# Softmax row sums of the node attention: eight full-width products spread over a unit, or eight 32-column products at its end

### What is the reference?

```python
def _mha(q, k, v, wq, wk, wv, wo):
    qh = (q @ wq).reshape(B, S, H, dh)          # H = 8, dh = 128
    kh = (k @ wk).reshape(B, S, H, dh)
    vh = (v @ wv).reshape(B, S, H, dh)
    scores = jnp.einsum('bqhd,bkhd->bhqk', qh, kh) / jnp.sqrt(dh)
    attn = jax.nn.softmax(scores, axis=-1)
    ctx = jnp.einsum('bhqk,bkhd->bqhd', attn, vh).reshape(B, S, d)
    return ctx @ wo
for c in range(6):
    q = ew[c, 0] * (nodes[in_q] @ We[eq] + be[eq])
    k = ew[c, 1] * (nodes[in_k] @ We[ek] + be[ek])
    v = ew[c, 2] * (nodes[in_v] @ We[ev] + be[ev])
    nodes[c] = act_w[c] * _mha(q, k, v, Wq[c], Wk[c], Wv[c], Wo[c]) + q
out = x + layernorm(first_attention) * silu(layernorm(nodes[5]))
```

### What does the change do?

In the six nodes, the eight row-sum products of a unit are no longer one per step. VectorE keeps a unit's eight pair sums in nine buffers (three old ones, and six in regions that are free then), and one step into the next unit TensorE does eight products together, each with a 32-column matrix of ones: pair sum j goes to partitions 32j to 32j+31 of `pL`, the second four accumulate on the first. `pL` then holds four different partial sums. VectorE splits it into a bf16 part and a bf16 remainder, and TensorE adds the four with two products with a 128 x 128 matrix of 1/32. Ln, Exp and `finish` move to later steps; the keys' length product moves from the context's spare bank to `pL`, and their squares in some units to step 3.

```diff
--- before.py
+++ after.py
@@ -90,6 +90,7 @@
     identb = e(nc.sbuf_tensor("identb", [128, 128], BF16))
     ones_sq = e(nc.sbuf_tensor("ones_sq", [128, 128], BF16))
     blk = e(nc.sbuf_tensor("blk", [128, 128], BF16))
+    part32 = e(nc.sbuf_tensor("part32", [128, 128], BF16))
     iscaled = blk
     beT = e(nc.sbuf_tensor("beT", [128, 160], F32))
     beTb = e(nc.sbuf_tensor("beTb", [128, 160], BF16))
@@ -125,6 +126,9 @@
 
     def wt(k, kc, c0, w):
         return wb[k][:, kc * 1024 + c0: kc * 1024 + c0 + w]
+
+
+    sum_hi, sum_lo = (lnt[:, j * 256:(j + 1) * 256].bitcast(BF16) for j in range(2))
 
     nodes = dag()
     XN, CTX = 2, 3
@@ -297,7 +301,9 @@
     exd = tally("exps")
     avm = tally("av")
     prd = tally("pair_sum")
-    lmm = tally("row_sum")
+    lmm = tally("row_sum_parts")
+    spd = tally("row_sum_split")
+    tmm = tally("row_sum")
     mkd = tally("masked")
     lnd = tally("recip")
     lnf = tally("row_ln")
@@ -321,7 +327,6 @@
             avm.mark(it)
             if tag != "l":
                 prd.mark(it)
-                lmm.mark(it)
             elif is_diag(*it):
                 mkd.mark(it)
         for i in range(2 if tag == "l" else 1):
@@ -332,6 +337,9 @@
         for u in units:
             lnf.mark(u)
             lnd.mark(u)
+            if tag != "l":
+                for t in (lmm, spd, tmm):
+                    t.mark(u)
             ctx.mark(u)
             if tag == "l":
                 for r in range(2):
@@ -462,6 +470,16 @@
         i = i % 3 if u[0] == "l" else i % 2
         return (qh[:, 0:QW], qh[:, QW:2 * QW], ksl[:, QW:2 * QW])[i]
 
+    def pair_slot(tag, i):
+
+        h, r = secs[tag][1][i][0][1], i % 9
+        if r < 3:
+            return prs[:, r * QW:(r + 1) * QW]
+        if r < 7:
+
+            return fch(CTX, 7, (r - 3) * QW, QW) if h < 7 else kh[:, (r - 3) * QW:(r - 2) * QW]
+        return fch(CTX, 6, (r - 7) * QW, QW) if h < 6 else bnc[:, (r - 7) * QW:(r - 6) * QW]
+
     def k_source(tag):
         return Bof[0] if tag == 0 else XN
 
@@ -483,6 +501,12 @@
                     ksl[:, (h % 2) * 1024 + kc * 128:(h % 2) * 1024 + kc * 128 + 128]
                 m = t.matmul(out, lhs, fch(k_source(tag), kc, qt * QW, QW), start=(kc == 0), stop=(kc == 7))
             return m
+
+        def row_total(u):
+
+            t.wait_ge(spd.sem, spd[u])
+            t.matmul(pL, part32[:, :], sum_hi, start=True, stop=False)
+            tmm.tell(t.matmul(pL, part32[:, :], sum_lo, start=False, stop=True), u)
 
         def norm_lhs(tag):
             return blk[:, :] if tag == "l" else ones_sq[:, :]
@@ -526,9 +550,11 @@
                         wait_tile(t, (sec, "T", k))
                         if first:
                             t.wait_ge(idv.sem, idv["rows"])
-                    if first and kind in ("y", "Z"):
-                        t.wait_ge(ctx.sem, ctx[secs[sec][0][-1]])
+                    if kind in ("y", "Z") and k % 4 == 0:
+                        t.wait_ge(ctx.sem, ctx[(sec, 7, k // 4)])
                     for kc in range(KC):
+                        if first and kind == "Z" and kc == 4:
+                            row_total(secs[sec][0][-1])
                         for g in range(2):
                             m = t.matmul(p[:, g * 512:(g + 1) * 512], fch(src, kc, k * 128, 128),
                                          wt(ww[0], kc, g * 512, 512), start=(kc == 0),
@@ -548,8 +574,10 @@
                     src = CTX if kind == "O" else (XN if nxt == 0 else Aof[nxt])
                     do, th = k // 2, k % 2
                     for kc in range(KC):
-                        if kind == "O" and first and kc == 7:
-                            t.wait_ge(ctx.sem, ctx[secs[sec][0][-1]])
+                        if first and kind == "O" and kc == 4:
+                            row_total(secs[sec][0][-1])
+                        if kind == "O" and k < 2 and kc == 7:
+                            t.wait_ge(ctx.sem, ctx[(sec, 7, 1 + 2 * k)])
                         if kind == "pq" and first and nxt > 0:
                             for j in range(2):
                                 wait_tile(t, (sec, "O", kc * 2 + j))
@@ -665,8 +693,6 @@
 
                         if ui >= 2:
                             t.wait_ge(ctx.sem, ctx[units[ui - 2]])
-                        for kb in makes_k(prev):
-                            t.wait_ge(knx.sem, knx[kb])
                         t.wait_ge(qnx.sem, qnx[u])
                     kc = 2 * p + r
                     m = t.matmul(pO[ui % 2], sl(Aof[tag], kc * 1024 + h * 128, 128), a[:, r * 512:(r + 1) * 512],
@@ -674,16 +700,20 @@
                 if r == 1:
                     avm.tell(m, seq[i])
 
-            def row_sums(i):
-                u, p = seq[i]
+            def row_sums(u):
+
+                i0 = seq.index((u, 0))
                 prev = before_unit(u)
-                t.wait_ge(prd.sem, prd[seq[i]])
-                if i == 0:
-                    wait_tile(t, last_in(sec, 3))
-                if p == 0 and prev is not None:
+                t.wait_ge(prd.sem, prd[(u, 7)])
+                if prev is not None:
                     t.wait_ge(lnf.sem, lnf[prev])
-                lmm.tell(t.matmul(pL, ones_sq[:, :], prs[:, (i % 3) * QW:(i % 3 + 1) * QW],
-                                  start=(p == 0), stop=(p == 7)), seq[i])
+                for kb in makes_k(u):
+                    t.wait_ge(knx.sem, knx[kb])
+                for half in range(2):
+                    for j in range(4):
+                        m = t.matmul(pL[32 * j:32 * j + 32, :], ones_sq[:, 0:32], pair_slot(tag, i0 + 4 * half + j),
+                                     start=(half == 0), stop=(half == 1), skip_group_check=True)
+                lmm.tell(m, u)
 
             def beside_last(i):
 
@@ -717,20 +747,18 @@
 
                 u, p = seq[i]
                 prev, nu = before_unit(u), after_unit(u)
-                bank = pO[(units.index(u) + 1) % 2]
                 if p == 5:
                     for kb in makes_k(u):
                         t.wait_ge(ksq.sem, ksq[kb])
                         if prev is not None:
-                            t.wait_ge(ctx.sem, ctx[prev])
-                        knm.tell(t.matmul(bank, norm_lhs(tag), sqb[:, QW:2 * QW], start=True, stop=True), kb)
+                            t.wait_ge(lnf.sem, lnf[prev])
+                        knm.tell(t.matmul(pL, norm_lhs(tag), sqb[:, QW:2 * QW], start=True, stop=True), kb)
                 if p == 7 and nu is not None:
                     t.wait_ge(qsq.sem, qsq[nu])
                     if prev is not None:
                         t.wait_ge(ctx.sem, ctx[prev])
-                    for kb in makes_k(u):
-                        t.wait_ge(knx.sem, knx[kb])
-                    qnm.tell(t.matmul(bank, norm_lhs(tag), sqb[:, 0:QW], start=True, stop=True), nu)
+                    qnm.tell(t.matmul(pO[(units.index(u) + 1) % 2], norm_lhs(tag), sqb[:, 0:QW],
+                                      start=True, stop=True), nu)
 
             def beside(i):
 
@@ -808,10 +836,12 @@
                         scores(i + 1)
                     if i < n:
                         norms(i)
-                    if i >= 2:
-                        row_sums(i - 2)
+                    if i >= 9 and i % 8 == 1:
+                        row_sums(seq[i - 2][0])
                     if i < n:
                         beside(i)
+                    if i >= 11 and i % 8 == 3:
+                        row_total(seq[i - 8][0])
 
         t.wait_ge(prm.sem, prm["abo"])
         t.wait_ge(idv.sem, idv["ident"])
@@ -903,10 +933,7 @@
                 s.wait_ge(ocp.sem, ocp[(u, 1)])
                 lnf.tell(s.activation(lnt[:, :], lnt[:, :], AF.Ln), u)
             else:
-                s.wait_ge(lmm.sem, lmm[(u, 7)])
-                prev = before_unit(u)
-                if prev is not None:
-                    s.wait_ge(ctx.sem, ctx[prev])
+                s.wait_ge(tmm.sem, tmm[u])
                 lnf.tell(s.activation(lnt[:, :], pL, AF.Ln), u)
 
         def row_exp(u):
@@ -942,9 +969,9 @@
                     sc = scal[:, 24 + tag:25 + tag]
                 exd.tell(s.activation(a, src, AF.Exp, bias=negM[:, ui % 3:ui % 3 + 1], scale=sc), (u, p))
                 prev = before_unit(u)
-                if prev is not None and p == (3 if tag == "l" else 1):
+                if prev is not None and p == (3 if tag == "l" else 4):
                     row_ln(prev)
-                if prev is not None and p == (3 if tag == "l" else 2):
+                if prev is not None and p == (3 if tag == "l" else 5):
                     row_exp(prev)
             row_ln(units[-1])
             row_exp(units[-1])
@@ -1040,7 +1067,7 @@
 
                     wait_tile(v, key)
                     if k == 0 and nxt in range(1, 6):
-                        v.wait_ge(lmm.sem, lmm[secs[nxt - 1][1][-1]])
+                        v.wait_ge(lmm.sem, lmm[secs[nxt - 1][0][-1]])
```

(30 more changed lines are left out.)

### What did one profiled run look like?

The page is one execution under the profiler, slowest core; times in us unless marked ns, Lnnn a source line. Parts: engine busy times, 40 slices in busy tenths (PEclk is TensorE's granted clock), DMA queues, the critical chain, the costliest instruction groups (busy, mean ns, idle before and its releaser), DMA issues.

```text
span 4560.3 us, 71140 instructions; the slowest of 8 cores (4542.0 to 4560.3 us)
## 1 busy us (share of the span) xinstructions
PE 4293.9 (94%) x19973; PEld 1837.4 (40%) x19973; DVE 2142.3 (47%) x4246; ACT 2565.5 (56%) x2614; POOL 205.1 (4%) x290
## 2 busy tenths in 40 slices
PE   7888899999999999999999999999999999999994
PEld 3222234444444444443443434444444444444432
DVE  4555541555414555334555235554245554255547
ACT  3677733677515678206777017676127784158875
POOL 1111200000000000000000000000000000000000
PEclk9899999999999999999999999999999999999997
DMA  6200144002161020443021360021240202300014
GB/s 141 32 1 1 19 79 59 14 15 43 40 93 30 14 47 6 111 58 48 14 46 23 93 89 20 15 43 22 59 76 15 44 17 59 86 6 6 6 33 157
DMA packets 190879, 202.87 MB, mean 44 GB/s; under 512 B 131910, under 2 KB 132086, under 8 KB 189944
## 3 DMA queue, kind: packets, MB, share of 16 engines
q0 software_dynamic: 45520, 91.24, 13.6%
q1 hardware_dynamic: 144768, 106.98, 8.8%
q10 hardware_dynamic: 232, 0.10, 0.0%
HBM read 234.98 MB, written 54.53 MB: 63 GB/s over the span
## 4 chain that ended last, share of the span: by engine, by line
PE 81%; DVE 6%; ACT 5%; issue 4%; DMA 2%; SPq 0%; POOL 0%; DVEq 0%; ACTq 0%; POOLq 0%
PE pt L557 13%; PE pt L632 13%; PE pt L672 12%; PE pt L533 10%; PE pt L476 8%; PE pt L484 7%; PE pt L685 6%; ACT att L943 5%; PE pt L777 3%; PE pt L564 2%; DVE stat L1235 2%; PE pt L660 2%; PE pt L626 1%; PE pt L733 1%; PE pt L726 1%
## 5 line engine op out<-in xcount | busy, mean ns | idle before, releaser
L943 ACT ACTIVATE att<-pt,negM,scal 128x1024 bf16<-128x1024 f32 x1536 | 1802.3, 1203 | 684.6 <-DVE negM L1131 330.1
L632 PE MATMUL pt<-qh,kh 128*128 128x512 bf16 x3072 | 913.8, 379 | 51.5 <-ACT att L943 39.2
L672 PE MATMUL pt<-att,slots 128*128 128x512 bf16 x3072 | 915.9, 379 | 14.5 <-issue 14.0
L1256 DVE TENSOR_TENSOR prs<-att 128x512 bf16<-128x512 bf16 x1536 | 643.2, 420 | 457.2 <-ACT att L943 435.0
L685 PE MATMUL pt<-prs,ones_sq 128*128 128x512 bf16 x1536 | 582.3, 379 | 0.7 <-ACT lnt L910 0.3
L476 PE MATMUL pt<-slots,wx 128*128 128x512 bf16 x1792 | 480.4, 384 | 6.5 <-DVE stat L1241 4.2
L632 PEld LDWEIGHTS pt<-qh,kh 128*128 128x128 bf16 x3072 | 285.9, 98 | 453.8 <-issue 156.2
L672 PEld LDWEIGHTS pt<-att,slots 128*128 128x128 bf16 x3072 | 299.3, 98 | 375.8 <-issue 25.4
L484 PE MATMUL pt<-slots,ksl 128*128 128x512 bf16 x1536 | 401.3, 379 | 11.2 <-DVE bnc L1333 5.7
L943 ACT ACTIVATE att<-pt,negM 128x1024 bf16<-128x1024 f32 (+1 forms) x320 | 298.2, 983 | 132.0 <-PE pt L626 132.0
L882 ACT ACTIVATE slots<-pt,beT 128x1024 bf16<-128x1024 f32 x56 | 62.3, 1113 | 506.3 <-PE pt L557 506.3
(11 more groups left out here) (169 smaller groups left out, 3384.2 us busy)
## 6 DMA issues: line engine op xcount, KB each, us to landing
slots<-n_sp SPq DMA_DIRECT2D x40, 512.0 KB, 14.5
wv<-fWe POOLq DMA_DIRECT2D x24, 512.0 KB, 18.9
wx<-fWq POOLq DMA_DIRECT2D x24, 512.0 KB, 12.2
wu<-fWv POOLq DMA_DIRECT2D x24, 512.0 KB, 15.8
wu<-fWo POOLq DMA_DIRECT2D x24, 512.0 KB, 11.7
n_sp<-slots SPq DMA_DIRECT2D x24, 512.0 KB, 2.6
wek_sp<-fWe POOLq DMA_DIRECT2D x5, 2048.0 KB, 31.9
wv<-fWk POOLq DMA_DIRECT2D x20, 512.0 KB, 10.5
```

Of the source, the lines that this page charges most:

```text
L632: m = t.matmul(out[:, r * 512:(r + 1) * 512], kh[:, hb * T + kc * 128:hb * T + (kc + 1) * 128], q, start=True, stop=True)
L672: m = t.matmul(pO[ui % 2], sl(Aof[tag], kc * 1024 + h * 128, 128), a[:, r * 512:(r + 1) * 512], start=(kc == 0), stop=(kc == 15))
L943: exd.tell(s.activation(a, src, AF.Exp, bias=negM[:, ui % 3:ui % 3 + 1], scale=sc), (u, p))
L1256: prd.tell(v.tensor_tensor(prs[:, (i % 3) * QW:(i % 3 + 1) * QW], a[:, 0:QW], a[:, QW:2 * QW], ALU.add), it)
```

### What were the times without the change?

| | before |
|---|---|
| time, median of 3 (lowest to highest) | 4563.51 us (4563.39 to 4949.23) |
| the profiled execution's own time | 4561.83 us |
| its span, slowest of 8 cores (all: 4542.0 to 4560.3) | 4560.3 us |
| mean granted TensorE clock of the cores | 0.983 to 0.984 |
| TensorE busy | 4293.9 us, 94% of the span |
| VectorE busy | 2142.3 us, 47% |
| ScalarE busy | 2565.5 us, 56% |
| chain that ended last | TensorE 81%, VectorE 6%, ScalarE 5%, issue 4%, DMA 2% |

### What did the forecast say?

The prediction took TensorE to set the pace in the node attention. Savings of 52 us (80 weight-fusing units), 35 us (88 with key work) and nothing (last head) gave 4563 - 87 = 4476 us, range 4420 to 4545.

### Faster or slower?

The edit cost 1.8% of the run time.

The changed kernel is slower: 4650 us against 4562 us, a ratio of 1.0185 (95% interval 1.0162 to 1.0209).

A forecast was written before the change was run, and what follows sets the result against it.

The forecast's parts named there:

- 32-column products run four at a time: Row-sum burst on TensorE: four column strips work side by side, carried over from half-height pairs spanning 0.39 us together.
- The strongest case put against the forecast: Strips run one after another: 0.42 us more in 168 units, 71 us, VectorE waits 25 us; over 2% slower: 0.07.
- What a unit's row sums take after: 0.84 us plus 0.1: TensorE per unit: two strip sets and two totals, 2 x 0.21 + 2 x 0.21 us, plus loading; 0.75 us saved.
- What the eight products cost before: 1.72 us, less two that filled a wait in units with key work only: TensorE per unit before: eight full-width products, 1.7 us; two partly filled the unit-end wait, so not all savings shorten the run.
- one wait of 0.60 us at a unit's end: TensorE's idle time at a unit's end, during the 3.1 us from query norm through guard and exponential to its scores.
- 0.65 and 0.4 us less: Saving per unit: about 0.65 us in 80 weight-fusing units (52 us), about 0.4 us in 88 with key work (35 us).
- held to have enough other work: The 80 weight-fusing units: other work fills TensorE's wait, so about 0.65 us each is saved, 52 us.
- VectorE has room for two more passes: Two more PSUM passes of about 0.75 us per unit fit, but may delay pair sums or evictions now and then.
- Moving the reciprocals: Ln, Exp and scaling put in later steps of the node attention: the prediction gave this no term.
- The last head's 24 units: nothing, as ScalarE paces them: Last head's units are near ScalarE's pace, 8 x 1.20 us of exponentials and a 1.26 us stall: no saving.

### Why was the prediction wrong?

**The main cause of the measured outcome.** The eight row-sum products of a unit stood half in steps in which TensorE is the pace and half in steps in which it would otherwise wait, and the change took them from both and put all that replaces them, burst and totals, into steps in which it is the pace. In a traced unit with key work only, the first part went from 0.86 us of row sums to 1.38 us (burst 0.64, totals 0.43, wait for the split 0.31), and the part that lost its 0.86 us of row sums did not get shorter (5.92 and 5.99 us). Three runs show it without reading a timeline. With seven of the eight products left out of the kernel before, only 0.49 us (units that fuse weights) and 0.72 us (key work only) of 1.51 us came back, 4457 us. With the eight left at full width and gathered one step into the next unit the kernel took 4729 us, 167 us more than before, and against the kernel with one of the eight its units are 1.52 and 1.50 us longer: gathered, the seven products cost all of their 1.51 us. And with one set of four strips moved from step 1, where TensorE is the pace, into step 7, where it waits, the changed kernel went from 4650 to 4613 us, though TensorE then works longer.

**The sum, from runs that differ by one step each.** Gathering the products, with the change's smaller moves of the keys' lengths: 4562 to 4729 us, +167. Strips in place of full width: 4729 to 4523 us, -206. Late Ln, Exp and scaling: 4523 to 4536 us, +13. Split and totals: 4536 to 4650 us, +114; with the split kept and only the two totalling products and the wait for them left out it was 4540 us, so they are nearly all of it. Together +88 us. The steps lead from one kernel to the next, so they add up to the result by themselves; what each costs is what they show. The smaller moves were not run apart from the gathering.

Point by point:

- *32-column products run four at a time.* Right. Eight started within 0.24 us, and the whole burst held TensorE for 0.64 us; eight in full take 1.72 us. With full-width products in their place the kernel was 206 us slower. The Trainium skill (TensorE: Matmul & The Clock Gate, the part on packing small matmuls by row and column tiling) reports 2.38x for three column tiles of 32. Here two sets of four, with the changes of width around them, come to 1.72 / 0.64 = 2.7x, and one set alone to 0.86 / 0.42 = 2.0x, so this trace agrees that column tiles run together, and one lone set gains less than the page's three. The strongest case put against the forecast, 4660 us, had nearly the measured time, but by luck: it was that strips run one after another, and they do not.
- *What a unit's row sums take after: 0.84 us plus 0.1.* Mis-sized. The totals took 0.43 us as forecast, but the burst took 0.64 us, about 0.2 us more than its two sets stream, and where keys are projected in two steps TensorE also waited 0.31 us for the split. In sum 1.07 us (units that fuse weights) and 1.38 us (key work only).
- *What the eight products cost before: 1.72 us, less two that filled a wait in units with key work only.* This is the step that failed. The share on the path was taken from one wait of 0.60 us at a unit's end, which is the idle time of the weight loads; between TensorE's products as they stream the pause there was 0.3 us. Leaving seven products out gave back 0.49 and 0.72 us, so with the eighth at its full 0.215 us the row sums cost about 0.71 and 0.94 us of the path. Putting 1.07 and 1.38 us there in their place is 0.37 and 0.44 us more, not 0.65 and 0.4 us less. With what late reciprocals cost (0.02 and 0.34 us, below) it makes 0.39 and 0.78 us, and the units grew by 0.41 and 0.79 us. The units that fuse weights, held to have enough other work, were the worse error in this step: TensorE waits there for VectorE to clear the bank of the fused weights (46.0 us in all after, 5.7 before) and of the queries (30.4 us, 7.0 before).
- *VectorE has room for two more passes.* Right: with the passes kept and only TensorE's totals left out the kernel took 4540 us, about the same as without both, 4536 us. They matter only as a wait ahead of the totals.
- *Moving the reciprocals.* Put at nothing in the forecast. With the split and totals left out, moving Ln, Exp and the scaling back to steps 1, 2 and 4 gave 0.34 us in units with key work only and 13 us in all. More than half of what these units gained came in the last unit of each head, 0.67 us each: there the query norm waits for the late scaling, 24 times in the changed kernel (12.1 us in sum).
- *The last head's 24 units: nothing, as ScalarE paces them.* They became shorter, 12.49 to 12.10 us. ScalarE's pace does not hide what TensorE does there: with the eight products gathered at full width they took 13.55 us. What in them gains from late Ln, Exp and scaling (11.67 us late, 12.38 us early, both without split and totals) was not tested.

### What carries over to other kernels?

On an engine that is 94% busy, a small product can still be free: ask of each step whether the engine or something else ends it, and count a product only where the engine does. Before gathering work to do it faster, look where the gathered block will stand; a block in the pacing step costs its full length, while here the same work spread over all steps cost a third to a half of it. Leaving the work out altogether in one run (here 105 us for 290 us of products) gives the ceiling of such a change before it is built.

### What did the runs show of the hardware?

A change between full-width and 32-column products is not free. Two sets of four strips take 0.64 us of TensorE and one set alone 0.42 us, where the streaming of 512 columns is 0.215 us for a set: about 0.2 us for going over and back, with one set between as with two. A set of four is thus worth 0.44 us over four full products alone (0.86 to 0.42 us), and 0.54 us each when two stand together (1.72 to 0.64 us).
